# Seams, entry of attention, and division of labour in the retention of a two-block macaron network

**Profile.** The page is one execution under the profiler, slowest core; times in us unless marked ns, Lnnn a source line. Parts: engine busy times, 40 slices in busy tenths (PEclk is TensorE's granted clock), DMA queues, the critical chain, the costliest instruction groups (busy, mean ns, idle before and its releaser), DMA issues. The chain is left out here.

```text
span 594.5 us, 12790 instructions
## 1 busy us (share of the span) xinstructions
PE 533.1 (90%) x4584; PEld 393.1 (66%) x4584; DVE 456.7 (77%) x1027; ACT 354.2 (60%) x610; POOL 236.0 (40%) x265
## 2 busy tenths in 40 slices
PE   2699999997999999889899799899999999889992
PEld 1588888775444444477788676578887666677761
DVE  4998887877888886165888869976656889876985
ACT  3757735432777777824877448755446655522883
POOL 2144423464443111002322226743435466661675
PEclk9989999997999999999999999999999999999997
DMA  7700001755510000001000001113556100010233
GB/s 251 260 1 1 0 3 48 186 142 143 154 43 3 1 2 1 2 6 61 1 0 1 2 10 45 53 35 88 145 143 166 29 3 2 1 44 2 63 102 119
DMA packets 41988, 35.12 MB, mean 59 GB/s; under 512 B 3408, under 2 KB 38608, under 8 KB 41936
## 3 DMA queue, kind: packets, MB, share of 16 engines
q1 hardware_dynamic: 40400, 30.22, 18.2%
q0 software_dynamic: 1536, 4.20, 2.4%
HBM read 15.53 MB, written 2.10 MB: 30 GB/s over the span
## 5 line engine op out<-in xcount | busy, mean ns | idle before, releaser
L1446 DVE TENSOR_REDUCE mx<-ps 128x2 f32<-128x512 f32 x128 | 82.0, 684 | 11.3 <-PE ps L588 10.0
L1051 ACT ACTIVATE work<-ps,small 128x1024 f32<-128x1024 f32 x64 | 71.0, 1116 | 27.3 <-PE ps L728 26.5
L691 PE MATMUL ps<-work,vaug 128*32 128x256 f32 (+1 forms) x1024 | 68.1, 361 | 6.8 <-DVE vouts L1544 5.5
L562 PE MATMUL ps<-late,stacks 128*128 128x256 f16 x512 | 63.4, 280 | 10.5 <-DVE stacks L1388 10.5
L1759 POOL TENSOR_TENSOR rstd<-ve,powers 128x2 f32<-128x2 f32 x24 | 17.2, 716 | 125.7 <-DVE ve L1340 125.7
L542 PE MATMUL ps<-late 128*128 128x256 f16 x512 | 60.7, 278 | 4.9 <-issue 2.7
L946 ACT ACTIVATE stacks<-ps,b1s 128x256 f32<-128x256 f32 x128 | 51.3, 469 | 20.1 <-PE ps L542 17.0
L562 PEld LDWEIGHTS ps<-late,stacks 128*128 128x128 f16 x512 | 51.1, 100 | 18.2 <-DVE stacks L1388 6.7
L611 PE MATMUL ps<-turned_x,wqk 128*128 128x256 f32 x256 | 60.6, 382 | 0.7 <-ACT turned_x L928 0.7
L542 PEld LDWEIGHTS ps<-late 128*128 128x128 f16 x512 | 50.0, 100 | 14.7 <-issue 6.9
L1388 DVE SCALAR_TENSOR_TENSOR stacks<-stacks,small 128x1024 f16<-128x1024 f32 x32 | 48.9, 1527 | 14.1 <-ACT stacks L954 13.6
(11 more groups left out here) (156 smaller groups left out, 1167.0 us busy)
## 6 DMA issues: line engine op xcount, KB each, us to landing
stacks<-ropes SPq DMA_DIRECT2D x128, 128.0 KB, 2.7
table<-in_c_tables SPq DMA_DIRECT2D x4, 512.0 KB, 7.9
out_x<-x SPq DMA_DIRECT2D x7, 256.0 KB, 2.1
x<-in_L_attn_x SPq DMA_DIRECT2D x1, 1536.0 KB, 13.4
wqkv<-in_L_attn_w_qkv SPq DMA_DIRECT2D x2, 768.0 KB, 6.6
stacks<-in_w1T SPq DMA_DIRECT2D x2, 512.0 KB, 6.6
stacks<-in_w2T SPq DMA_DIRECT2D x1, 1024.0 KB, 10.0
vouts<-in_gatewT SPq DMA_DIRECT2D x1, 626.0 KB, 4.0
```

The source lines that it names most:

```text
L562: m = nc.tensor.matmul(bank(5 + p, TT, D)[:, j, :], hx[:, p, ft, j * P:(j + 1) * P], w2q[:, ft, :], start=(ft == 0 and hx is hh), stop=(ft ...
L691: m = nc.tensor.matmul(to[32 * g:32 * g + 32, cols], vaug[:, p, j, h, :], rhs, start=(j == 0), stop=(j == TT - 1), tile_position=(0, 32 * g))
L1051: nc.scalar.activation(probs[:, q % 2, j], ps[:, 2 + 2 * j:4 + 2 * j, :].rearrange("p a (b n) -> p (a b) n", b=2), ACT.Exp, scale=sc(S_SCA ...
L1446: V.tensor_reduce(mx[:, p, j, 8 * e + pair:8 * e + pair + 2], bank(base + e, 2, T), AX.X, ALU.max).then_inc(max_done, 1)
```

**Timings so far.**

| what | before |
|---|---|
| time, median of 3 (lowest, highest) | 596.74 us (595.67, 597.25) |
| time of the profiled execution, its span | 596.35 us, 594.5 us |
| mean granted clock of TensorE | 0.981 |
| TensorE busy, instructions | 533.1 us (90%), 4584 |
| VectorE busy | 456.7 us (77%) |
| ScalarE busy | 354.2 us (60%) |
| GpSimd busy | 236.0 us (40%) |
| longest waits of TensorE by line | L562 for VectorE L1388: 10.5 us, 4 times; L490 for VectorE L1348: 8.0 us, 2 times; L588 for VectorE L1446: 5.1 us, 8 times |

**Reference program.**

```python
x = x + 0.5 * ffn(ln(x))          # ternary weights 256 -> 1024 -> 256, exact gelu
x = x + attention(ln(x))          # 16 heads of 16, rotary q and k, softmax
x = x + 0.5 * ffn(ln(x))          # the same weights
x = x + 0.5 * pool_gate(ln(x))    # argmax over 626 scores picks a row of a table, or keeps ln(x)
x = x + retention(ln(x))          # below
x = x + 0.5 * pool_gate(ln(x))

def retention(x):                 # x here is ln(x)
    q, k, v = split(x @ w_qkv)    # q and k turned by xpos, 16 heads of 16
    s = (q @ k.T) / 4 * decay_mask            # causal, one decay for each head
    yn = group_norm(s @ v) * gn_weight + gn_bias   # over the 16 features of a head
    return (silu(x @ w_g) * yn) @ w_proj
```

**Patch.** Beginning: the two halves of w1 are loaded by rows instead of columns, the gelu scales follow the first normalisation, and the low part of row 0 follows the first quantised quarter of w1. In both ffn stages TensorE's step 1 is unrolled ahead of the loop. The scaling of the second rotation tables moves from the second ffn stage to the output stage of attention; the centring of the value weights moves from VectorE in that output stage to GpSimd ahead of it. Attention begins with two instead of four first scores of row 1, and the missing ones are made one in each unit of the first row. In the gate stage before the retention the next stage's first two normalisations stand ahead of the search for the largest score. In the retention one VectorE operation masks two banks, the third bank's scores are made last, and ScalarE instead of VectorE copies the turned heads and squares them from PSUM. At the end GpSimd adds row 5 before it gathers row 6.

```diff
                 def step(b, p, h):
                     if present(b):
                         up(b, p)
-                    if isinstance(b, int) and b == (NB - 1, NB - 3)[r]:
-                        spread_max(r)
+                    if r == 0 and isinstance(b, int) and b == NB - 1:
+                        spread_max(0)
...
-                pipeline_by_two(pe, step)
+                pipeline_by_two(pe, step, lead=2)
...
-                for f in range(4):
-                    if f == 2:
-                        hold_clock(5, 6)
-                        turn_max(0, 0)
+                for f in range(2):
-                hold_clock(5, 6)
+                hold_clock(4, 6)
+                turn_max(0, 0)
+                hold_clock(10, 6)
...
-                    begun = 4 if b == 0 else FIRSTS_AHEAD
+                    begun = 2 if b == 0 else FIRSTS_AHEAD
...
+                    def first_unit():
+
+                        pe.wait_ge(mT_ready, 1)
+                        for g in (2, 0, 1, 3):
+                            turned_score(0, 0, 0, g)
+                            m = less_max(0, 0, 0, g)
+                        m.then_inc(st_done, 1)
+
                     def unit(u):
                         q, j = u // 2, u % 2
+                        if b == 0 and u == 0:
+                            return first_unit()
...
-                            if b == 0 and u >= 8 + 4 - FIRSTS_AHEAD:
+                            for _ in range(FIRSTS_IN_FIRST[u] if b == 0 else 0):
...
-                    for i, (kj, tj) in enumerate(((0, 0), (0, 1), (1, 1))):
+                    for i, (kj, tj) in enumerate(((0, 0), (1, 1), (0, 1))):
...
-                    pe.wait_ge(masked, b * 8 + (2 * q + 2))
+                    pe.wait_ge(masked, b * 4 + (q + 1))
...
                     if present(b):
                         weigh(b, p, 0)
                         scores_T(b, p, 2)
+                        weigh(b, p, 1)
                     if preceding(b):
                         turn_heads(b - 1, 1 - p, 1, 1)
                     if present(b):
-                        weigh(b, p, 1)
                         scores_T(b, p, 3)
...
+                    if r == 0 and b == 2:
+                        spread_max(1)
...
-                    act.wait_ge(rs_done, b * 12 + (3 * q + 2))
+                    act.wait_ge(rs_done, b * 12 + (3 * q + 3))
-                    nc.scalar.activation(probs[:, q % 2, 0, :, P:T], bank(3 * (q % 2) + 1, 4, P), ACT.Copy).then_inc(copied, 1)
-
-                def square(b, p, j):
-
-                    act.wait_ge(heads_kept, b * 2 + (j + 1) + START)
-                    nc.scalar.activation(ysq[:, j], yc[:, p, j], ACT.Square).then_inc(squared, 1)
+                    nc.scalar.activation(probs[:, q % 2, 0, :, P:T], bank(3 * (q % 2) + 2, 4, P), ACT.Copy).then_inc(copied, 1)
+
+                def keep_turned_heads(b, p, j):
+
+                    act.wait_ge(o_turned, b * 2 + (2 * NB + j + 1) + START)
+                    if j == 0:
+                        wait(act, gated, b - 1)
+                    turned_heads = bank(7, H, 32)[:, :, 0:HD]
+                    nc.scalar.activation(yc[:, p, j], turned_heads, ACT.Copy)
+                    nc.scalar.activation(ysq[:, j], turned_heads, ACT.Square).then_inc(heads_kept, 1)
...
                         if isinstance(b, int) and b == 0:
                             high(1, NB - 1)
+                    if preceding(b):
+                        keep_turned_heads(b - 1, 1 - p, 0)
+                    if present(b):
                         keep_heads(b, p, 0, 1)
-                    if present(b):
                         past(b, 2)
+                        keep_heads(b, p, 1, 1)
                     if preceding(b):
-                        square(b - 1, 1 - p, 0)
-                    if present(b):
-                        keep_heads(b, p, 1, 1)
+                        keep_turned_heads(b - 1, 1 - p, 1)
+                    if present(b):
                         past(b, 3)
-                    if not present(b):
+                        keep_heads(b, p, 2, 1)
+                    else:
                         first_keep_out(1)
-                    if preceding(b):
-                        square(b - 1, 1 - p, 1)
-                    if present(b):
-                        keep_heads(b, p, 2, 1)
                     if preceding(b):
                         root_of_variance(b - 1)
 
...
-                absolute_sum(w1raw[:, :, w1_half(half)], over1[:, :, w1_half(half)], in_w1[half], (8, 10)[half])
+                absolute_sum(w1raw[:, half], over1[:, half], in_w1[half], (8, 10)[half])
...
-                gelu_scales()
                 for b in range(2):
                     normalise(0, b, b)
-                low(0, 0)
+                gelu_scales()
                 dve.wait_ge(totalled, 1)
                 threshold(bank(7)[:, 0:1])
                 for q in range(FT // 2):
                     quantize_w1(q)
+                    if q == 0:
+                        low(0, 0)
...
-                    if isinstance(b, int) and b == (NB - 1, NB - 2)[r]:
-                        scale_tables(r)
+                    if r == 0 and isinstance(b, int) and b == NB - 1:
+                        scale_tables(0)
...
-                def mask(b, q, j):
-
-                    dve.wait_ge(rs_done, b * 12 + (3 * q + 2 * j + 1))
-                    if j == 0:
-                        dve.wait_ge(pv_done, b * QUADS + (NB * QUADS + q - 1))
-                    V.tensor_tensor(probs[:, q % 2, j, :, 0:P], bank(3 * (q % 2) + 2 * j, 4, P),
-                                    causal.unsqueeze(1).to_broadcast([P, 4, P]), ALU.mult).then_inc(masked, 1)
-
-                def keep_heads(b, p, j):
-
-                    dve.wait_ge(o_turned, b * 2 + (2 * NB + j + 1) + START)
-                    V.tensor_copy(yc[:, p, j], bank(7, H, 32)[:, :, 0:HD]).then_inc(heads_kept, 1)
+                def mask(b, q):
+
+                    dve.wait_ge(rs_done, b * 12 + (3 * q + 2))
+                    dve.wait_ge(pv_done, b * QUADS + (NB * QUADS + q - 1))
+                    units = ps[:, 3 * (q % 2):3 * (q % 2) + TT, :].rearrange("p j (g n) -> p j g n", g=4)
+                    V.tensor_tensor(probs[:, q % 2, :, :, 0:P], units,
+                                    causal.unsqueeze(1).unsqueeze(1).to_broadcast([P, TT, 4, P]), ALU.mult).then_inc(masked, 1)
 
...
-                        dve.wait_ge(squared, b * 2 + (j + 1))
+                        dve.wait_ge(heads_kept, b * 2 + (j + 1) + START)
...
                     if isinstance(b, int) and b == NB:
                         first_fetches(1)
                     for i in range(4):
-                        if present(b):
-                            mask(b, i // 2, i % 2)
                         if two_back:
                             refine(b - 2, p, i)
+                        if present(b) and i < 2:
+                            mask(b, i)
                     if two_back:
                         refine(b - 2, p, 4)
-                    if preceding(b) and present(b - 1):
-                        keep_heads(b - 1, 1 - p, 0)
-                    if present(b):
-                        mask(b, 2, 0)
-                        mask(b, 2, 1)
-                    if preceding(b) and present(b - 1):
-                        keep_heads(b - 1, 1 - p, 1)
-                    if present(b):
-                        mask(b, 3, 0)
-                        mask(b, 3, 1)
+                    if present(b):
+                        mask(b, 2)
+                        mask(b, 3)
...
-                        centre_values()
+                        scale_tables(1)
...
+                        for _, next_l in next_norm("gate", r) if b in (NB - 2, NB - 1) else ():
+                            dve.wait_ge(xn_ready, next_l * NB)
+                            dve.wait_ge(turned, next_l * NB + b + 1 - NB)
+                            normalise(next_l, b + 2 - NB, p)
...
-                        for _, next_l in next_norm("gate", r) if b in (NB - 2, NB - 1) else ():
-                            dve.wait_ge(turned, next_l * NB)
-                            normalise(next_l, b + 2 - NB, p)
...
+            def centre_values():
+                wv = wqkv[:, :, 2 * D:].rearrange("p k (h d) -> p k h d", h=H)
+                ws, wm = (t[:].rearrange("p (k h) -> p k h", k=KT) for t in (wsum, wmean))
+                pool.wait_ge(in_att1, 16 * 3)
+                G.tensor_copy(ws, wv[:, :, :, 0]).then_inc(centre_step, 1)
+                for d in range(1, HD):
+                    pool.wait_ge(centre_step, d)
+                    G.tensor_tensor(ws, ws, wv[:, :, :, d], ALU.add).then_inc(centre_step, 1)
+                pool.wait_ge(centre_step, HD)
+                G.tensor_scalar(wm, ws, -1.0 / HD, 0.0, ALU.mult, ALU.add).then_inc(centre_step, 1)
+                pool.wait_ge(centre_step, HD + 1)
```

(47 more changed lines are left out.)

**Effect.** Change in run time: -0.37%.

The changed kernel took 593.95 us (median of 9, 592.27 to 595.89) against 596.31 us for the kernel before in the same comparison: a ratio of 0.9963, with a 95% interval from 0.9948 to 0.9978. It is faster by 0.37%, 2.4 us, where 8.2 us were forecast. The profiled execution took 595.48 us, its span is 593.4 us, 1.1 us shorter than before's.

What follows compares the result with a forecast made beforehand. TensorE was taken to bound the kernel almost everywhere (90% busy), its seam waits winnable; 2 + 2.8 + 3.8 - 1.1 + 2 + 0.3 - 1 = 8.8 us, taken as 8.2, so 588.5 us, range 583.5 to 593.0 us.

Steps and rivals of the forecast that it cites:

- the waits at the seams: Long TensorE waits between stages, with TensorE 90% busy; the change goes at four of them, taken as what can be won.
- the output stage of attention: Attention's output stage: scaling of tables comes back in place of 1.6 us of value centring, costing 1.1 us.
- the retention: Retention stage: masks and head copies not the bound; two whole masks stand inside a ring; 1 us of loss taken.
- the first ffn stage: Wait of 4.80 us at 29.23: step 1 leaves the loop, first down-projection starts earlier; about 2 us gained.
- a ring from row to row: Retention: gating, variance, root and refinement follow in a ring; two masks inside cost about 0.5 us in some five steps.
- The discount: Retention: loss of about 0.5 us in each of some five steps, unless variance slips ahead of GpSimd's; taken as 1 us.
- The entry of attention: Wait of 2.64 us: TensorE starts some 3.5 us earlier, but VectorE's maxima set the step's end; 2.8 us gained.
- The end of the second ffn stage: Wait of 3.36 us at 339.09 behind table scaling: removing it gives 2.4 us, plus 1.4 us of TensorE's clock.
- The seam into the second projection: Wait of 2.35 us at 386.31, ahead of the second projection: earlier normalisation ends it and gives 2 us.
- The end: End of the kernel: the change there gives 0.3 us.

**Why the prediction was wrong.**

The prediction said that the waits at the seams bound the kernel, that four of them would shrink by 10.6 us in all, and that 1.1 us would be lost in the output stage of attention and 1 us in the retention; of a sum of 8.8 us it took 8.2. The kernel gained 2.4 us. The main cause is two steps that failed: the retention, where 1 us of loss was forecast, lost 2.7 us, and the first ffn stage, where 2 us of gain were forecast, lost 1.25 us in one profile and 1.77 us in another. The retention is the larger loss, the first ffn stage the larger miss. Both lost time to a chain on other engines that the change made no shorter or made longer.

**The largest loss: the retention, which was seen but sized too small.** The step said that the new masks stand in a ring from row to row, of ScalarE's root of the variance, VectorE's refinement of it, GpSimd's gating, and VectorE's next variance operation, which ends with the gating; that they cost 0.5 us a row in some five rows, 2.5 us; and then it discounted this to 1 us in case the small variance operation slipped in ahead of GpSimd. The discount is the term that failed. In the six rows between the first and the last the operation never slipped in: it took 0.76 to 1.03 us, where it takes 0.18 us unhindered, and ended with the gating each time. The ring was there before the change too, with four one-bank masks in it where two of two banks now stand; the new order made it longer, from 8.57 to 8.89 us a row on average over six rows, which is 1.9 us, and another 0.8 us lie ahead of the first root and behind the seventh. The stage grew from 71.76 to 74.47 us, 2.7 us, of which 0.6 came back in the output stage behind it. With the old retention put back alone it was 71.75 us long and the kernel took 588.69 us against 593.95 for the changed one; that this is near the 588.5 us of the forecast is chance, as only 2.7 us of the difference lie in the stage. With the new retention kept and only that 128 x 32 operation moved to ScalarE, the stage took 70.48 us and the kernel 588.74 us, against 74.52 and 593.58 us for the changed kernel on the same chip. So the order of the new masks and copies cost time because VectorE's variance operation was held until GpSimd had finished; whether they are worth anything without the ring is open, as the old retention was not run with that operation on ScalarE. The Trainium skill, "SBUF — State Buffer", section "SBUF: two separate sides", calls the port pair that VectorE in its two-port modes shares with GpSimd an exclusive lock for a whole instruction; the trace agrees, the operation ending at 480.09 us when GpSimd's ended at 480.05.

**The first ffn stage: the wrong step.** The step said that starting the first down-projection earlier turns a wait of 4.80 us into about 2 us of gain, part of it lost to the later residue of the first tile. It started 2.4 us earlier and the stage became 1.25 and 1.77 us longer in two profiles. The wait did not belong to the down-projection: VectorE's work list sets when the third row's low part is ready (begun 34.45 and 33.78 us after the start, 33.99 before), and that releases the next 32 products. TensorE spent its wait there instead, 3.01 us, and the products behind it ran 5.33 us instead of 3.67 at a granted clock of 0.67. Before the change the clock was lost as well, but behind the wait of 4.80 us, on sixteen products of the down-projection (3.16 us instead of 1.91), and the third row's products followed without a further wait. With step 1 put back into the loop the stage took 71.86 us (71.77 before the change), 1.2 to 1.7 us less than in the changed kernel, and the kernel 591.02 us against 593.95; the rest of that difference is not in this stage.

**The entry of attention: right.** 2.8 us were forecast; from the turning of the maxima to the output it is 114.14 us against 117.25 before, 3.1 us. TensorE's first weighing of values stands 3.5 us nearer to that turning (6.93 us instead of 10.45), as the step said, and a part of that is lost on the way. No run put this step back alone, nor the next two; they are judged by the lengths of their stages.

**The end of the second ffn stage: right.** 3.8 us were forecast, 2.4 of waiting and 1.4 of clock; it gave 4.0 us, and the wait fell from 3.36 to 1.21 us.

**The output stage of attention: right.** The scaling of tables was to cost 1.1 us there, and cost 1.2 us.

**The seam into the second projection: half right.** The step said that normalising earlier ends a wait of 2.35 us ahead of the projection and gives 2 us. The wait went, but inside the projection TensorE waited 1.99 us in one profile of the changed kernel and 1.51 us in another for ScalarE's copy of the values, which queues behind a gather. Gate and projection together changed from 104.88 us to 105.18 and 103.42 us; in four more profiles of kernels with the early normalisations they took 102.79 to 103.56 us. So 1.3 to 2.1 us were gained in five of six profiles and nothing in one, where the gather landed late. With the normalisations put back alone the two stages took 106.51 us, 1.7 us of it clock lost behind the returned wait, yet the median time did not change (593.7 us); how much of the gain reaches the time is not settled.

**The end: too small to matter.** 0.3 us were forecast; the last two stages together are 0.06 us shorter.

In sum, in the two profiles of the changed kernel the first stage missed by 3.2 to 3.8 us, the retention by 1.7 to 1.8 us and the seam into the projection by 0.5 to 2.3 us.

**What to carry to other kernels.**

A long wait of the bounding engine belongs to the chain that ends it: before moving work into it, read when that other engine is ready for the next thing, or the wait only moves, here with the clock behind it. When an operation ends time after time at the same moment as one of another engine, look for what they share, and see whether the two close a ring from row to row; what makes such a ring longer is paid in every row, here 0.3 us, while the engine as a whole has time to spare (VectorE was busy for 57.2 of 74.5 us). A small operation in such a ring can be moved to an engine that does not take part in the sharing; here that took 4.0 us off the stage. And where a kernel scatters by 6 us, as this one did, a difference of 3 us in median time is read beside the lengths of the stages.

**What the runs showed of the hardware.**

GpSimd can be the one that is held up, too: its power operation on two elements a partition took 1.80 us at 30.94, alongside a VectorE operation of 1.28 us that had begun 0.05 us earlier, and 0.70 us at 38.27, with VectorE idle. But in the kernel before it took 0.71 us alongside the same VectorE operation, begun 0.04 us earlier, so when such a hold sets in is not shown.

TensorE's clock is one of two levels, 1.2 and 2.4 GHz, and in the 5.17 us behind the wait of 3.01 us in the first ffn stage the mean was 0.67 of the higher. The length of a wait alone does not tell what the clock does behind it: after a wait of 1.51 us eight products took 1.99 us, after one of 1.99 us 2.90 us, with a mean granted clock of 0.78 over the two microseconds from 390; but behind a wait of 2.35 us in the kernel before, the clock stayed at 1.00, and behind one of 2.39 us at the same place, with the two normalisations ahead of the retention put back, the mean was 0.63 over 4.56 us.

The indirect gather ahead of the copy of the values landed at different times after its issue, and the wait inside the projection followed it: 2.8 us and a wait of 0.91 us with step 1 in the loop, 3.4 and 1.51 us in the repeat of the changed kernel, 3.5 and 1.64 us with the variance on ScalarE, 3.9 and 1.99 us in the first profile of the changed kernel. The median of all gathers is 2.8 us in each of these profiles.
